# A graph kernel's zeroing rows on every other partition, and its feature bias as a weight row

## The diff under test

The zeroing index is computed in an f32 tile, offset so that an unused entry is 0, and a matmul with `every_other` puts the entry of partition p on partition 2p; entries on odd partitions become out of bounds. The zeroing DMAs take 101 partitions in place of 51. The edge attributes come in three columns of three 32-row tiles (the ninth is zeros), with a row of ones under them; the weight gets the bias as row 97, and three f32 matmuls of 192, 192 and 128 columns take the place of the bias matmul and the two. The vector steps that built the bias operand go.

```diff
-        "wt": (P, (P // ed * a,)), "bt": (P, (a,)), "bt_part": (P, (3,)),
+        "wt": (3 * ed + 1, (3 * a,)),
...
-        zero_idx = [carve([NSMALL + ENDS], i32) for _ in range(NPARTS)]
+        zero_at = carve([NZ], f32)
+        zero_idx = [carve([NZ], i32) for _ in range(NPARTS)]
...
-        attr_in = [carve([2, P], f32) for _ in range(NATTR)]
+        attr_in = [carve([3, P], f32) for _ in range(NATTR)]
...
-        SIZE_CUTS = (0, 8, 13, 25, 29)
+        SIZE_CUTS = (0, 8, 13, 25, 26, 30)
...
-                e.dma_start(attr_in[n % NATTR], attr[:, n, :, :]).then_inc(s_attr[n % NATTR], 16)
+                e.dma_start(attr_in[n % NATTR][0:ONES_AT], attr[:, n, :, :]).then_inc(s_attr[n % NATTR], 16)
...
                 if phase == 2:
                     e.wait_ge(s_size, size_no(k, "hop_f"))
+                    e.wait_ge(s_size, size_no(k, "zero_at"))
+                    e.matmul(ps[:, 0:NZ], every_other[0:NB + CL - 1, :], zero_at[0:NB + CL - 1, :], start=True, stop=True).then_inc(s_size_ps, 1)
+                if phase == 3:
+                    e.wait_ge(s_size, size_no(k, "zero_idx"))
...
-                e.matmul(z, ones_bf[:], b3r(bias_bf[:], TS, A), start=True, stop=False, skip_group_check=True)
-                for q in range(2):
-                    mm = e.matmul(bank[ZB][:, q * 256:(q + 1) * 256], attr_in[s % NATTR][:, q, :], wt, start=False, stop=True, skip_group_check=True)
+                for q in range(3):
+                    w = min(3, TS - 3 * q) * A
+                    mm = e.matmul(bank[ZB][:, q * 3 * A:q * 3 * A + w], attr_in[s % NATTR][0:ONES_AT + 1, q, :], wt[:, 0:w], start=q == 0, stop=True, skip_group_check=True)
...
-                    sized(e.tensor_scalar(unplaced, units[:, 0:NSMALL], 8.0 * BIG, None, ALU.add))
+                    sized(e.tensor_scalar(unplaced, units[:, 0:NSMALL], -8.0 * BIG, None, ALU.add))
...
-                    sized(e.scalar_tensor_tensor(zero_idx[k][:, NSMALL:NZ], zero_v, 8.0 * BIG, zero_f, ALU.mult, ALU.add))
+                    sized(e.scalar_tensor_tensor(zero_at[:, NSMALL:NZ], zero_f, -8.0 * BIG, zero_v, ALU.add, ALU.mult))
...
+                    e.wait_ge(s_size_ps, size_ps_no(k, "zeros"))
+                    sized(e.tensor_scalar(zero_idx[k], ps[:, 0:NZ], 8.0 * BIG, None, ALU.add))
...
+            e.tensor_scalar(every_other[:], iota_row[:], 0.5, iota_col[:, 0:1], ALU.mult, ALU.is_equal)
...
+            for q in attr_in:
+                ins = e.memset(q[ONES_AT:ONES_AT + 1], 1.0)
+            ins.then_inc(s_attr_one, 1)
...
-                e.indirect_dma_start(out=zrows, out_offset=bass.IndirectOffsetOnAxis(ap=zero_idx[k][0:NB + CL - 1, r:r + 1], axis=0),
-                                     in_=zsrc[0:NB + CL - 1, 0:unit * ROW], in_offset=None, bounds_check=n_ch[k] * CH // unit - 1, oob_is_err=False).then_inc(s_zero_ends, 16)
+                e.indirect_dma_start(out=zrows, out_offset=bass.IndirectOffsetOnAxis(ap=zero_idx[k][0:2 * (NB + CL) - 3, r:r + 1], axis=0),
+                                     in_=zsrc[0:2 * (NB + CL) - 3, 0:unit * ROW], in_offset=None, bounds_check=n_ch[k] * CH // unit - 1, oob_is_err=False).then_inc(s_zero_ends, 16)
...
-    attr = attr.reshape(-1, 2, quad, P, ed).transpose(2, 4, 0, 1, 3).reshape(P, -1, 2, P)
+    tiles = np.zeros((total // (8 * P), 9, P, ed), np.float32)
+    tiles[:, :8] = attr.reshape(-1, 8, P, ed)
+    attr = tiles.reshape(-1, 3, 3, P, ed).transpose(2, 4, 0, 1, 3).reshape(3 * ed, -1, 3, P)
...
+        wt[3 * ed, q] = a[g + "b_time"]
```

More of the change, by code:

```diff
@@ L18, in weight_columns @@
     return {
-        "wd": (P, (k, a)), "wt": (P, (P // ed * a,)), "bt": (P, (a,)), "bt_part": (P, (3,)), "wf_node": (a, (a,)), "wf_time": (a, (a,)), "wu": (a + 1, (d,)),
+        "wd": (P, (k, a)), "wt": (3 * ed + 1, (3 * a,)), "wf_node": (a, (a,)), "wf_time": (a, (a,)), "wu": (a + 1, (d,)),
         "w1": (P, (k, sh1)), "we1": (P, (e, k, h1)), "w2": (P, (k, sh2)), "w3": (P, (out,)), "we2": (P, (e, h2)),
@@ L69, in gnn_ffn @@
     NZ = NSMALL + ENDS
+    ONES_AT = 3 * ED
     TN = 4
@@ L101, in gnn_ffn @@
         s_out = [sem(f"s_out{i}") for i in range(2)]
-        s_iota, s_zeros, s_const, s_narrow, s_bias, s_units = sem("s_iota"), sem("s_zeros"), sem("s_const"), sem("s_narrow"), sem("s_bias"), sem("s_units")
+        s_iota, s_zeros, s_const, s_narrow, s_attr_one, s_units = sem("s_iota"), sem("s_zeros"), sem("s_const"), sem("s_narrow"), sem("s_attr_one"), sem("s_units")
         s_hi, s_lo_all, s_keys, s_one = sem("s_hi"), sem("s_lo_all"), sem("s_keys"), sem("s_one")
@@ L137, in gnn_ffn @@
         wd, wf_node, wf_time = views["wd"], views["wf_node"], views["wf_time"]
-        wt, bt, bt_part = views["wt"], views["bt"], views["bt_part"]
+        wt = views["wt"]
         wu = views["wu"]
@@ L156, in gnn_ffn @@
         spread_bf = sb("spread_bf", [S, E_ // 2, P], bf16)
-        bias_bf = sb("bias_bf", [P, A], bf16)
         iota_row = sb("iota_row", [P, P], f32)
@@ L162, in gnn_ffn @@
         step_back = sb("step_back", [P, P], f32)
+        every_other = sb("every_other", [P, P], f32)
         minus_ident = sb("minus_ident", [P, P], bf16)
@@ L256, in gnn_ffn @@
         idx_i = carve([G], i32, GP)
[L257 to L260, removed]
         srcg_i = carve([G, SETS], i32, GP)
@@ L343, in gnn_ffn @@
             "cnt", "halved", "n_blocks", "blocks_to", "rows_i", "chunks_i", "rows_f", "chunks", "first", "row0", "begin", "place", "placed", "started", "hop_f", "hop0", "hop1",
-            "raised", "units_i", "odd", "units_f", "units", "unplaced", "zero_idx_small", "end", "zero_f", "zero_v", "zero_idx", "offs", "total", "half", "half_f", "load_rows"))}
-        SIZE_PS = {name: i + 1 for i, name in enumerate(("begin", "hop", "offs"))}
+            "raised", "units_i", "odd", "units_f", "units", "unplaced", "zero_at_small", "end", "zero_f", "zero_v", "zero_at", "zero_idx", "offs", "total", "half", "half_f", "load_rows"))}
+        SIZE_PS = {name: i + 1 for i, name in enumerate(("begin", "hop", "zeros", "offs"))}
         def size_no(k, name):
@@ L507, in sync_program @@
                             e.wait_ge(s_lo_all, 1)
-                            e.wait_ge(s_bias, 7)
                             e.wait_ge(s_keys, 4)
@@ L640, in tensor_program @@
                 count_bucket(0, b)
-            for phase in range(3):
+            for phase in range(4):
                 sizes(0, phase)
             e.wait_ge(s_w, 16)
-            e.wait_ge(s_bias, 7)
+            e.wait_ge(s_attr_one, 1)
             features(0)
@@ L883, in size_step @@
                     after("units")
-                    sized(e.tensor_scalar(unplaced, units[:, 0:NSMALL], 8.0 * BIG, None, ALU.add))
+                    sized(e.tensor_scalar(unplaced, units[:, 0:NSMALL], -8.0 * BIG, None, ALU.add))
                 elif i == 21:
                     after("unplaced")
-                    sized(e.scalar_tensor_tensor(zero_idx[k][:, 0:NSMALL], odd[:, 0:NSMALL], -8.0 * BIG, unplaced, ALU.mult, ALU.add))
+                    sized(e.tensor_tensor(zero_at[:, 0:NSMALL], odd[:, 0:NSMALL], unplaced, ALU.mult))
                     sized(e.scalar_tensor_tensor(col_f[:, 4:5], col_f[:, 2:3], 1.0, col_f[:, 1:2], ALU.mult, ALU.add))
@@ L893, in size_step @@
                     after("zero_f")
-                    sized(e.tensor_scalar(zero_v, zero_f, 1.0 / ENDS, col_f[:, 4:5], ALU.mult, ALU.is_ge))
+                    sized(e.tensor_scalar(zero_v, zero_f, 1.0 / ENDS, col_f[:, 4:5], ALU.mult, ALU.is_lt))
                 elif i == 24:
                     after("zero_v")
-                    sized(e.scalar_tensor_tensor(zero_idx[k][:, NSMALL:NZ], zero_v, 8.0 * BIG, zero_f, ALU.mult, ALU.add))
+                    sized(e.scalar_tensor_tensor(zero_at[:, NSMALL:NZ], zero_f, -8.0 * BIG, zero_v, ALU.add, ALU.mult))
                 elif i == 25:
+                    e.wait_ge(s_size_ps, size_ps_no(k, "zeros"))
+                    sized(e.tensor_scalar(zero_idx[k], ps[:, 0:NZ], 8.0 * BIG, None, ALU.add))
+                elif i == 26:
                     e.wait_ge(s_size_ps, size_ps_no(k, "offs"))
@@ L901, in size_step @@
                     sized(e.tensor_scalar(tot_i[:], ps[0:1, 500:501], float(CL - 1), 171.0, ALU.add, ALU.mult))
-                elif i == 26:
+                elif i == 27:
                     after("total")
                     sized(e.tensor_scalar(tot_i[:], tot_i[:], 9, None, ALU.arith_shift_right))
-                elif i == 27:
+                elif i == 28:
                     after("half")
                     sized(e.tensor_scalar(last_load[:], tot_i[:], -1.0, None, ALU.add))
-                elif i == 28:
+                elif i == 29:
                     after("half_f")
@@ L1067, in vector_program @@
             e.wait_ge(s_hi, 2)
[L1069 to L1087, removed]
             for i in range(SORT_STEPS):
@@ L1094, in vector_program @@
                     size_step(0, i - NB - 1)
-                if 30 <= i < 37:
```

(17 more changed lines are left out.)

## The computation

```python
time_feat = relu(edge_attr @ W_time.T + b_time)             # 212500 x 64
sums      = segment_sum(time_feat, src, num_segments=n)     # by the source node
counts    = segment_sum(ones, src, num_segments=n)
node_time_feat = sums / maximum(counts, 1)[:, None]
# then: fuse with the node's own feature, project up, add to x; layer norm; experts
```

## Where the time went without the edit

| | before |
|---|---|
| median of three runs | 2745.51 us |
| the profiled execution's own time | 2737.14 us |
| its span | 2735.3 us |
| TensorE busy | 2342.2 us (86%) |
| VectorE busy | 1830.7 us (67%) |
| ScalarE busy | 1369.0 us (50%) |
| GpSimd busy | 1123.5 us (41%) |
| GpSimd's DMA queue | 49,344 packets, 110.52 MB |

### One profiled run, no edit

One profiled execution on the slowest core, in us unless ns is written; L12 is line 12 of the kernel. 1 busy time (PEld: TensorE's weight loads), 2 busy tenths in 40 slices (PEclk: granted clock), 3 DMA queues, 4 the chain that ended last, 5 costly groups with the idle time before them and its releaser, 6 DMA issues.

```text
span 2735.3 us, 75112 instructions
## 1 busy us (share of the span) xinstructions
PE 2342.2 (86%) x28615; PEld 1826.0 (67%) x28615; DVE 1830.7 (67%) x4877; ACT 1369.0 (50%) x2931; POOL 1123.5 (41%) x917
## 2 busy tenths in 40 slices
PE   5657776788888898899999998868878999999999
PEld 1535554567777777677778777767775777676776
DVE  8857453567567887567877676568885566655655
ACT  1546665667666666766666666500002334333333
POOL 0745665666666666666566666600000000000000
PEclk7878997899999999999999999999998999999999
DMA  2333333355445555456655655456761111111110
GB/s 64 106 102 95 120 107 111 105 167 166 152 154 158 166 166 163 128 178 182 182 178 178 181 177 168 145 171 196 199 196 48 35 53 35 53 38 50 53 35 32
DMA packets 256190, 341.47 MB, mean 125 GB/s; under 512 B 41292, under 2 KB 228749, under 8 KB 255019
## 3 DMA queue, kind: packets, MB, share of 16 engines
q1 hardware_dynamic: 206372, 225.31, 28.7%
q0 software_dynamic: 49344, 110.52, 11.7%
q10 hardware_dynamic: 117, 0.85, 0.1%
HBM read 197.25 MB, written 179.83 MB: 138 GB/s over the span
## 4 chain that ended last, share of the span: by engine, by line
PE 68%; issue 8%; DMA 6%; DVE 6%; ACT 5%; another core or an unknown queue 2%; POOL 2%; DVEq 2%; ACTq 0%; POOLq 0%; SPq 0%
PE bank L635 15%; PE moved L605 12%; PE bank L718 8%; PE moved L731 6%; DMA table<-arena 6%; PE bank L591 5%; PE bank L609 4%; ACT arena L1357 3%; PE bank L726 2%; PE bank L682 2%; PE bank L801 2%; PE moved L766 2%; PE bank L618 2%; PE bank L759 2%
## 5 line engine op out<-in xcount | busy, mean ns | idle before, releaser
L1546 POOL DMA_INDIRECT table<-arena x832 | 1052.2, 1265 | 678.4 <-ACT arena L1363 469.6
L1363 ACT ACTIVATE arena<-moved 128x588 bf16<-128x588 f32 x832 | 547.5, 658 | 220.3 <-PE moved L605 81.8
L605 PE MATMUL moved<-arena 128*128 128x196 bf16 x4992 | 616.3, 260 | 3.9 <-ACT arena L1363 1.8
L1357 ACT ACTIVATE arena<-bank 128x512 f32<-128x512 f32 x624 | 373.2, 598 | 342.4 <-PE bank L591 177.8
L605 PEld LDWEIGHTS moved<-arena 128*128 128x128 f16 x4992 | 465.9, 100 | 106.6 <-issue 19.6
L1029 DVE TENSOR_TENSOR sums<-sums,bank 128x130 f32 x912 | 264.1, 290 | 362.3 <-PE bank L635 153.0
L1115 DVE TENSOR_TENSOR arena<-arena 128x3072 f16<-128x3072 f16 x208 | 364.9, 1754 | 185.4 <-PE moved L605 149.2
L1556 POOL TENSOR_TENSOR arena<-arena 128x4 f32<-128x4 f32 (+1 forms) x25 | 24.9, 997 | 893.7 <-DVE arena L1274 893.7
L635 PE MATMUL bank<-arena 128*128 128x65 bf16 x8208 | 321.9, 194 | 58.0 <-DVE arena L1015 37.3
L609 PE MATMUL bank<-arena,minus_ident 128*128 128x512 bf16 x416 | 176.0, 423 | 218.7 <-ACT arena L1357 163.1
L635 PE MATMUL bank<-arena,w_all 128*128 128x65 bf16 x8208 | 314.9, 193 | 37.3 <-DVE w_all L1015 25.2
(11 more groups left out here) (230 smaller groups left out, 3110.7 us busy)
## 6 DMA issues: line engine op xcount, KB each, us to landing
arena<-table SPq DMA_DIRECT2D x304, 441.0 KB
arena<-in_attr SPq DMA_DIRECT2D x208, 128.0 KB
table<-arena POOLq DMA_INDIRECT x832
x_ln<-arena SPq DMA_DIRECT2D x98, 128.0 KB
arena<-in_x SPq DMA_DIRECT2D x97, 128.0 KB
arena<-x_ln SPq DMA_DIRECT2D x24, 512.0 KB, 4.7
out_rows<-arena SPq DMA_DIRECT2D x24, 512.0 KB, 3.3
fused_node<-arena SPq DMA_DIRECT2D x98, 32.0 KB
```

The costliest lines, as they stand in the source:

```text
L605: mm = e.matmul(moved8[:, 4 * (n % 2) + h, 0:PW], slot_hot[s % NSLOT][:, t, h * P:(h + 1) * P], upper(s, 0, PW)[:, t, :], start=j == 0, st ...
L1357: return e.activation(part_of_pay(s, c0, A), z, ACT.Relu)
L1363: e.activation(row_buf[n % NROWS], moved8[:, 4 * (n % 2):4 * (n % 2) + 3, 0:PW], ACT.Copy).then_inc(s_rows, 1)
L1546: e.indirect_dma_start(out=tables[k], out_offset=bass.IndirectOffsetOnAxis(ap=dest[s % 3][:, a:a + 1], axis=0), in_=row_buf[n % NROWS].rea ...
```

## Measured

The edit cost 4.2% of the run time.

After the change the kernel takes 2860.97 us (median of ten runs, 2847.81 to 2867.90), before it 2744.10 us in the same comparison (2735.72 to 2758.55): a ratio of 1.0417 of the two means, 95% interval 1.039 to 1.0443. It is 117 us slower, and the forecast was 2640 with a range of 2585 to 2830.

What follows compares the result with a forecast made beforehand. It took scatters waiting behind zeroing DMAs (141 us between 70 and 550 us), then TensorE from 560 us, to bind the kernel. 2745 - 40 (features) - 70 (spreading) = 2635 us; predicted 2640, range 2585 to 2830.

Steps and rivals of the forecast that it cites:

- What binds the stage: From 70 to 550 us, scatters into the table wait for zeroing DMAs late on a few DMA engines: 141 us.
- its two stretches: Parts of the scatter waits in which no engine computes and 0.66, then 0.18 of 16 DMA engines are busy.
- engines are given by partition: In the zeroing DMAs, used rows on every other partition halve the busiest DMA engine's rows, saving 70 us of 141.
- engines given by the count of rows: Rival for the zeroing DMAs: 101 rows go to fewer engines than 51, up to 280 us more; slower side's chance 0.31.
- the slower side: Zeroing waits grow by up to 280 us, giving 2985 us; slower by over 0.5% had chance 0.31.
- the milder price: Zeroing waits become only a half longer to twice as long, giving 2800 to 2850 us for the kernel.
- the faster side: Zeroing waits fall by about half, 70 us; kernel faster by over 0.5% had chance 0.62.
- The term of the features: Dropping the bias matmul, 378 ns in each of 208 TensorE steps, 79 us, saves half: 40 us.

## Afterwards

### Why the prediction was wrong

The kernel got 117 us slower because a zeroing DMA of 101 rows is carried by one DMA engine where one of 51 rows is carried by three. The stage in which tables are zeroed grew from 458 to 559 us.

**What binds the stage was read rightly.** The forecast said that the edge loop, while tables are zeroed, waits for scatters that stand in GpSimd's DMA queue behind zeroing DMAs, because a few DMA engines are late with the zeroing rows. That held in every run: where the late engines changed, the zeroing stage changed, from 406 to 564 us, with about the same work of the computing engines in it. Two readings under it were too wide. The forecast called each wait 25 us or more, but of the eight that make up its 141 us three are 24.5 to 26.5 us and the others 2 to 19. It said that no engine computes in them, but in the first of its two stretches, from 130 to 134 us, VectorE was busy for 3.67 of 4 us and GpSimd for 3.39.

**The step that failed: "engines are given by partition".** From it the forecast took that spreading the used rows over every other partition halves the rows on the busiest engine and saves 70 us. The cause of the slowdown is the number of rows in a zeroing DMA, empty ones counted, not their position: 101 is prime, 51 is three times 17. With the rows left on 51 contiguous partitions and all else of the change kept, the kernel took 2763.83 us; with two more rows that write nothing, 53 (also a prime), it took 2850.27, about what the change itself takes at 2860.97. With the rows spread as in the change and one empty row added, 102 = 6 x 17, it took 2714.81; with 128 rows, 2706.66. Position was the same within each pair, and empty rows were added in both, once for a loss of 86 us and once for a gain of 146 us. Neither position nor the number of dropped entries can do that.

In the waits after the change, two zeroing DMAs are outstanding and the DMA share is 0.13 of 16 engines: one engine for each DMA. The largest zeroing DMA writes 46 units of 18.8 KB. After the change they moved one behind another from 130.5 to 167 us, 0.70 us each where nothing slowed them, and the wait for them ended at 168 us. With 128 rows the same 46 units moved up to 16 at once and took 3.1 us. The forecast had this as its rival: engines given by the count of rows. The Trainium skill, "DMA: Bandwidth & Descriptors", "Why a DMA increments its semaphore by 16 and not by 1", has the engines used as the largest number up to 16 that divides the outer dimension, so 1 for 53 and 101, 3 for 51, 6 for 102 and 16 for 128. The traces agree with each of these: as many units of one zeroing DMA were under way at once. The rule was at hand and decided the sign; giving it 0.31 rather than the larger chance was the error.

**What the waits are worth was mis-sized on both sides.** On the slower side the forecast's price was up to 280 us, each wait three times as long, and 2800 to 2850 us in all for waits a half longer to twice as long. (By its own sum that case is 2705 + 70 to 2705 + 141, so 2775 to 2846.) By the chain of waits, landings in the stage went from 141 us to 262 us (46.9% of 559), 1.9 times as much, and the stage grew by 101 us. So the milder price was about right: without the features' 40 us, which did not come, that case is 2815 to 2886, and 2861 lies in it. Landings did not triple with the rows on one engine; a unit took 1.07 us in the mean before the change and 0.79 after it. Why they were slower on three engines is open.

On the faster side a wait is worth less. With 102 rows, six engines in place of three, half the rows fell on the busiest engine, as the forecast wanted. 105 us of landings vanished (141 to 36), where it had counted 70, but the stage was only 42 us shorter. With 128 rows 121 us vanished and the stage was 52 us shorter, since TensorE's own matmuls took their place in the chain.

**The term of the features was mis-sized: 40 us forecast, none measured.** With the features' part and the zeroing on 51 contiguous partitions the ratio to before is 1.0058 (1.0019 to 1.0098). The forecast priced the bias matmul at the 378 ns that its row in the trace shows, and counted half. Matmuls overlap, and from the start of the burst to the next matmul it went only from 1.08 to 0.95 us: 0.13 us a step, 27 us in 208 steps, with six weight loads for five. Nor did the loop return that: from the last zeroing DMA to the last feature matmul it took 1227.8 us before and 1247.2 in that run, where TensorE's wait for ScalarE before it takes off the rounded part rose from 66.1 to 84.4 us. The other four kernels with the new features took 1232.7 to 1251.4 us there, so single profiles of the same code differ by up to 19 us, and none is shorter than before. Why the loop did not get shorter is open; the features' part was not run by itself.

### What to carry to other kernels

Look at the number of rows of a DMA before their position: a prime count, here 53 and 101, can leave one engine with everything, and the scatters behind it in the queue then wait for that engine. Empty rows that fill up to a count with a large divisor of at most 16 repaired it here: 102 and 128 rows. Price a matmul by what the burst around it takes from start to start, not by the mean duration of its row. When a wait is taken away, count what waits right behind it; here 121 us of waits removed were worth 52 us, while 121 us added cost 101.

### What the runs showed of the hardware

- Two empty rows in an indirect DMA, 53 for 51, made GpSimd's issue 1571 ns long rather than 1123, and 102 rows were issued in 1096 ns where 101 took 2210. The issue follows the rows on each engine, not the rows of the DMA: 974 ns with 8 on each, about 1100 with 17, 1571 with 53 and 2210 with 101. That is some 13 ns for each, an estimate from these differences.
- The packets of GpSimd's queue go the same way: 44,640 with 8 rows on each engine, 49,344 with 17 (both 51 and 102 rows), 67,920 with 53 and 92,688 with 101, at the same 110.5 to 110.7 MB. The added packets are mostly of 4 bytes: 21,478 of these with 51 rows and 61,801 with 101.
- One DMA engine moved a unit of 18,816 bytes in 0.70 us when little but two zeroing DMAs moved, 27 GB/s. At that pace 17 rows, the share of one of three engines, take 12 us, an estimate, and the kernel before waited 25 to 26 us. Such a wait spans two zeroing DMAs: their 87 units moved from 122.7 to 148.5 us, three at a time at first and then up to seven, and a unit took up to 2.45 us.
